# A decoder layer with 64 experts: remainders of the down weights on VectorE, four experts' raw weights held

**Profile.** The page is one execution under the profiler, slowest core; times in us unless marked ns, Lnnn a source line. Parts: engine busy times, 40 slices in busy tenths (PEclk is TensorE's granted clock), DMA queues, the critical chain, the costliest instruction groups (busy, mean ns, idle before and its releaser), DMA issues. The chain is left out here.

```text
span 1921.7 us, 30328 instructions
## 1 busy us (share of the span) xinstructions
PE 1530.8 (80%) x10066; PEld 1162.7 (61%) x10066; DVE 1063.2 (55%) x1907; ACT 1028.2 (54%) x1918; POOL 752.1 (39%) x494
## 2 busy tenths in 40 slices
PE   3898988989678888988988952688878888788883
PEld 2676776777564274265266230577777777677773
DVE  4766666676454265256247237766555555555553
ACT  3545554555436836936945930355555555555551
POOL 2444344444200000000000002058888888788875
PEclk9999999999889998988989975589999999999987
DMA  5000000000010020020020010178889898889995
GB/s 195 1 24 12 23 23 13 23 22 8 20 44 1 6 84 1 1 89 1 1 88 1 1 62 0 35 231 233 232 242 239 232 242 229 237 227 241 243 241 79
DMA packets 86096, 188.60 MB, mean 98 GB/s; under 512 B 14505, under 2 KB 14761, under 8 KB 86000
## 3 DMA queue, kind: packets, MB, share of 16 engines
q1 hardware_dynamic: 56752, 117.93, 19.6%
q0 software_dynamic: 28672, 68.33, 15.6%
q10 hardware_dynamic: 576, 0.98, 0.2%
HBM read 143.53 MB, written 46.66 MB: 99 GB/s over the span
## 5 line engine op out<-in xcount | busy, mean ns | idle before, releaser
L1494 POOL DMA_INDIRECT out_dram<-ex_y,target x128 | 240.8, 1882 | 87.0 <-DMA out_dram<-ex_y,target 50.1
L1577 DVE TENSOR_TENSOR ex_wl<-ex_raw,ex_wh 128x1024 fp32r<-128x1024 f32 (+1 forms) x128 | 138.9, 1125 | 221.7 <-ACT ex_wh L1522 221.7
L893 ACT ACTIVATE stage<-xa_ring 128x1024 f32<-128x1024 f32 x256 | 239.0, 1039 | 23.4 <-PE xa_ring L1115 23.4
L793 POOL TENSOR_TENSOR xa_ve<-xa_mv,xa_eps 128x4 f32<-128x4 f32 x8 | 1.6, 202 | 583.6 <-DVE xa_mv L915 583.6
L273 POOL TENSOR_TENSOR sa_prob<-sa_prob,sa_rinv 128x1024 f32<-128x1024 f32 x64 | 121.3, 1896 | 244.8 <-DVE sa_rinv L436 244.8
L331 ACT ACTIVATE sa_prob<-sa_sc_ps,sa_nmax 128x256 f32<-128x256 f32 x256 | 118.0, 473 | 111.1 <-DVE sa_nmax L423 111.1
L1626 PE MATMUL ex_bx<-ident,ex_xg 128*128 128x128 f32 x512 | 79.6, 305 | 116.5 <-DMA ex_xg<-xn,token 116.5
L1479 POOL DMA_INDIRECT ex_xg<-xn,token x128 | 129.4, 1011 | 104.3 <-issue 93.6
L1522 ACT ACTIVATE ex_wh<-ex_raw 128x1024 fp32r<-128x1024 f32 (+1 forms) x128 | 100.7, 834 | 120.0 <-DMA ex_raw<-in_L_ffn_up_proj_dram 116.8
L1485 POOL TENSOR_TENSOR ex_dl<-ex_rawd,ex_dh 128x1024 fp32r<-128x1024 f32 x64 | 155.0, 2422 | 10.6 <-ACT ex_dh L1527 9.2
L1127 PE MATMUL xa_out<-stage,xa_v 128*17 128x512 f32 x1024 | 140.2, 619 | 21.5 <-ACT stage L893 13.1
(11 more groups left out here) (215 smaller groups left out, 4249.0 us busy)
## 6 DMA issues: line engine op xcount, KB each, us to landing
ex_raw<-in_L_ffn_gate_proj_dram SPq DMA_DIRECT2D x64, 384.0 KB, 4.0
ex_raw<-in_L_ffn_up_proj_dram SPq DMA_DIRECT2D x64, 384.0 KB, 5.9
ex_rawd<-in_L_ffn_down_proj_dram SPq DMA_DIRECT2D x64, 256.0 KB, 2.7
ex_rawd<-in_L_ffn_down_proj_dram SPq DMA_DIRECT2D x128, 128.0 KB, 2.9
sa_x<-in_x_dram SPq DMA_DIRECT2D x16, 256.0 KB, 2.6
x<-sa_x SPq DMA_DIRECT2D x16, 256.0 KB, 2.0
stage<-in_ctx_dram SPq DMA_DIRECT2D x16, 256.0 KB, 3.6
stage<-x SPq DMA_DIRECT2D x16, 256.0 KB, 4.5
```

What stands on the lines that cost most here:

```text
L893: act.activation(prob[:, u // 2 % 2, 2 * (u % 2):2 * (u % 2) + 2, :], ring[u % 3][:], ACT.Exp, scale=D2 ** -0.5).then_inc(s_ex[u % 3], 1)
L1494: pool.indirect_dma_start(out=out, out_offset=bass.IndirectOffsetOnAxis(target[:, at:at + 1], 0), in_=y[:, e % RING, j, :], in_offset=None ...
L1577: dve.tensor_tensor(lo, src, hi.bitcast(F32), ALU.subtract).then_inc(s_wl, 1)
```

**Timings so far.**

- time, median of 3 runs (range): 1918.99 us (1910.86 to 1924.21)
- the profiled execution: time, span: 1923.88 us, 1921.7 us
- busy, share of the span: PE, DVE, ACT, POOL: 80%, 55%, 54%, 39%
- experts stage, from 1244 us on: scatters (out_dram), issue to landing, between 1300 and 1890 us: 4.7 / 7.0 / 8.7 us (least, median, most)
- the scatter issued at 1517.88 us: landing, in the chain of waits: 7.41 us
- the last expert's remainder on GpSimd, at 1889.34 us: 2.93 us
- gathers (ex_xg), issue to landing, median: 4.9 us
- wait of TensorE's transposes for gathers, between 1300 and 1890 us: 101.0 us, 51 times

**Task.**

```python
xe = jnp.zeros((E, CAP, d), x.dtype).at[se, pos].set(xf[tok], mode='drop')     # E 64, CAP 256, d 512
h = jax.nn.silu(jnp.einsum('ecd,edi->eci', xe, gate_proj)) * jnp.einsum('ecd,edi->eci', xe, up_proj)   # i 192
ye = jnp.einsum('eci,eid->ecd', h, down_proj)
contrib = jnp.where(valid[:, None], ye[se, posc], 0.0) * flat_w[order][:, None]
out = jnp.zeros((m, d), x.dtype).at[tok].add(contrib)
```

**Modification.** The raw weights and their semaphores move to a class that lives across routing and experts and holds four experts. The first four are loaded in `route`. The last 64 rows of the down weights (128 to 191) are loaded to partitions 0 to 63 alone instead of to both halves. VectorE takes the down weights' remainders, in two operations at the end of a step, and writes the second into partitions 64 to 127 of the rounded part's tile. ScalarE copies the rounded h of the last 64 rows to both halves, and its remainder has a tile of its own.

```diff
-def route(nc, consts, logits, token, target, xn3):
+class ExpertWeights:
+    AHEAD = 4
+    def __init__(self, nc, ctx, w_gate, w_up, w_down):
+        m = Phase(nc, ctx, "ew")
+        self.gate_up, self.down = (w_gate, w_up), w_down
+        self.raw = m.sb("raw", [P, self.AHEAD, 2, C, I])
+        self.rawd = m.sb("rawd", [P, self.AHEAD, 2, D])
+        self.ld_w = [m.sem(f"ld_w{i}") for i in range(self.AHEAD)]
+        self.ld_d = [m.sem(f"ld_d{i}") for i in range(self.AHEAD)]
+        ctx.callback(m.clear)
...
+    def load_gate_up(self, sp, e, i):
+        for n, w in enumerate(self.gate_up):
+            sp.dma_start(self.raw[:, i, n].rearrange("p c f -> p (c f)"),
+                         self.expert(w, e).rearrange("a (p c) f -> p (a c f)", c=C)).then_inc(self.ld_w[i], 16)
+    def load_down(self, sp, e, i):
+        w, rest = self.expert(self.down, e), I - P
+        sp.dma_start(self.rawd[:, i, 0, :], w[:, 0:P, :].rearrange("a p d -> (a p) d")).then_inc(self.ld_d[i], 16)
+        sp.dma_start(self.rawd[0:rest, i, 1, :], w[:, P:I, :].rearrange("a p d -> (a p) d")).then_inc(self.ld_d[i], 16)
+def route(nc, consts, logits, token, target, xn3, weights_of):
...
             sp.dma_start(k_sb[:], consts).then_inc(ld, 16)
+            for e in range(weights_of.AHEAD):
+                weights_of.load_gate_up(sp, e, e)
+                weights_of.load_down(sp, e, e)
...
-def experts(nc, ident, token, target, xn3, w_gate, w_up, w_down, out):
+def experts(nc, ident, token, target, xn3, weights_of, out):
...
-        raw = m.sb("raw", [P, 2, 2, C, I])
-        rawd = m.sb("rawd", [P, 2, 2, D])
+        raw, rawd, ld_w, ld_d = weights_of.raw, weights_of.rawd, weights_of.ld_w, weights_of.ld_d
-        dl = m.sb("dl", [P, 2, 2, D], F32R)
+        dl = m.sb("dl", [P, 2, D], F32R)
-        hl = m.sb("hl", [P, 2, CAP], F32R)
+        hl = m.sb("hl", [P, 2, 2, CAP], F32R)
...
-        ROUNDS = (E - 2) // RING
+        ROUNDS = (E - RING - 1) // RING
...
         def _(sp):
-            def load(e, i, r):
-                wait(sp, s_wl, 2 * e - 2)
-                for n, w in enumerate((w_gate, w_up)):
-                    sp.dma_start(raw[:, i, n].rearrange("p c f -> p (c f)"), expert(w, e).rearrange("a (p c) f -> p (a c f)", c=C)).then_inc(ld_w[i], 16)
-                wait(sp, s_dl, e - 1)
-                w = expert(w_down, e)
-                sp.dma_start(rawd[:, i, 0, :], w[:, 0:P, :].rearrange("a p d -> (a p) d")).then_inc(ld_d[i], 16)
-                for rows in (slice(0, R), slice(R, P)):
-                    sp.dma_start(rawd[rows, i, 1, :], w[:, P:I, :].rearrange("a p d -> (a p) d")).then_inc(ld_d[i], 16)
             def step(e, k, r):
-                if not isinstance(e, int) or e < E - 2:
-                    load(e + 2, k % 2, 2 * r + k // 2 + 1)
+                if not isinstance(e, int) or e < E - RING:
+                    wait(sp, s_wl, 2 * e + 2)
+                    weights_of.load_gate_up(sp, e + RING, k)
+                    wait(sp, s_dl, DL * e + DL)
+                    weights_of.load_down(sp, e + RING, k)
...
         def _(pool):
-            def low(e):
-                pool.wait_ge(s_dh, START + e + 1)
-                pool.tensor_tensor(dl[:, e % 2], rawd[:, e % 2], dh[:, e % 2].bitcast(F32), ALU.subtract).then_inc(s_dl, 1)
...
-                low(e)
...
         def _(act):
...
-                act.wait_ge(ld_d[i], 48 * (r + 1))
+                act.wait_ge(ld_d[k], 32 * (r + 1))
                 wait(act, s_dn, 2 * e - 2)
-                act.activation(dh[:, i], rawd[:, i], ACT.Copy).then_inc(s_dh, 1)
+                act.activation(dh[:, i, 0], rawd[:, k, 0], ACT.Copy).then_inc(s_dh, 1)
+                act.activation(dh[0:R, i, 1], rawd[0:R, k, 1], ACT.Copy).then_inc(s_dh, 1)
...
                 act.activation(hh[0:R, i, 1], h[0:R, i, 1], ACT.Copy).then_inc(s_hh, 1)
+                act.activation(hh[R:2 * R, i, 1], h[0:R, i, 1], ACT.Copy).then_inc(s_hh, 1)
...
         def _(dve):
...
+            def down_weights(e, i, k):
+                dve.wait_ge(s_dh, START + 2 * e + 1)
+                dve.tensor_tensor(dl[:, i], rawd[:, k, 0], dh[:, i, 0].bitcast(F32), ALU.subtract).then_inc(s_dl, 1)
+                dve.wait_ge(s_dh, START + 2 * e + 2)
+                dve.tensor_tensor(dh[R:2 * R, i, 1], rawd[0:R, k, 1], dh[0:R, i, 1].bitcast(F32),
+                                  ALU.subtract).then_inc(s_dl, 1)
...
-                dve.tensor_tensor(hh[R:2 * R, i, 1], h[0:R, i, 1], hh[0:R, i, 1].bitcast(F32), ALU.subtract).then_inc(s_hl, 1)
+                dve.tensor_tensor(hl[0:R, i, 1], h[0:R, i, 1], hh[0:R, i, 1].bitcast(F32), ALU.subtract).then_inc(s_hl, 1)
...
                     store(e - 1, (k - 1) % RING, r - (k == 0))
+                if ahead:
+                    down_weights(e + 1, 1 - i, (k + 1) % RING)
...
             def down(e, i):
-                pe.wait_ge(s_dl, START + e + 1)
+                pe.wait_ge(s_dl, START + 2 * e + 2)
+                pe.wait_ge(s_hh, START + 3 * e + 3)
                 pe.wait_ge(s_hl, START + 2 * e + 2)
...
                     pe.matmul(by[j][:], hh[:, i, 1, at], dh[:, i, 1], start=False, stop=False)
-                    pe.matmul(by[j][:], hh[:, i, 1, at], dl[:, i, 1], start=False, stop=True).then_inc(s_dn, 1)
+                    pe.matmul(by[j][:], hl[0:R, i, 1, at], dh[0:R, i, 1], start=False, stop=True).then_inc(s_dn, 1)
```

More of the change, by code:

```diff
@@ L1183, in _, with expert @@
             batches(pe, boundary, middle)
-def route(nc, consts, logits, token, target, xn3):
+class ExpertWeights:
[8 more added lines that the diff above has]
+        ctx.callback(m.clear)
+    def expert(self, a, e):
+        return a[e:e + 1] if isinstance(e, int) else a[bass.ds(e, 1)]
+    def load_gate_up(self, sp, e, i):
[7 more added lines that the diff above has]
+def route(nc, consts, logits, token, target, xn3, weights_of):
     NONE = E * CAP
@@ L1371, in _ @@
             dve.wait_ge(s_slot, 2)
-def experts(nc, ident, token, target, xn3, w_gate, w_up, w_down, out):
+def experts(nc, ident, token, target, xn3, weights_of, out):
     R = I - P
-    RING = 4
+    RING, DL = weights_of.AHEAD, 2
     with ExitStack() as ctx:
         m = Phase(nc, ctx, "ex")
-        raw = m.sb("raw", [P, 2, 2, C, I])
-        rawd = m.sb("rawd", [P, 2, 2, D])
+        raw, rawd, ld_w, ld_d = weights_of.raw, weights_of.rawd, weights_of.ld_w, weights_of.ld_d
         wh = m.sb("wh", [P, 2, C, 3, P], F32R)
@@ L1397, in experts @@
         by = [m.ps(f"by{i}", [P, D]) for i in range(2)]
-        ld_w = [m.sem(f"ld_w{i}") for i in range(2)]
-        ld_d = [m.sem(f"ld_d{i}") for i in range(2)]
         ld_g = [m.sem(f"ld_g{k}") for k in range(RING)]
@@ L1438, in gate_of @@
             return slice(D + e, D + e + 1) if isinstance(e, int) else bass.ds(e + D, 1)
-        def expert(a, e):
-            return a[e:e + 1] if isinstance(e, int) else a[bass.ds(e, 1)]
         block = m.main_block()
@@ L1446, in _ @@
         def _(sp):
-            def load(e, i, r):
-                wait(sp, s_wl, 2 * e - 2)
-                for n, w in enumerate((w_gate, w_up)):
-                    sp.dma_start(raw[:, i, n].rearrange("p c f -> p (c f)"), expert(w, e).rearrange("a (p c) f -> p (a c f)", c=C)).then_inc(ld_w[i], 16)
-                wait(sp, s_dl, e - 1)
-                w = expert(w_down, e)
-                sp.dma_start(rawd[:, i, 0, :], w[:, 0:P, :].rearrange("a p d -> (a p) d")).then_inc(ld_d[i], 16)
-                for rows in (slice(0, R), slice(R, P)):
-                    sp.dma_start(rawd[rows, i, 1, :], w[:, P:I, :].rearrange("a p d -> (a p) d")).then_inc(ld_d[i], 16)
-            def step(e, k, r):
-                if not isinstance(e, int) or e < E - 2:
-                    load(e + 2, k % 2, 2 * r + k // 2 + 1)
-            def first():
-                load(0, 0, 0)
-                load(1, 1, 0)
+            def step(e, k, r):
+                if not isinstance(e, int) or e < E - RING:
[3 more added lines that the diff above has]
+                    weights_of.load_down(sp, e + RING, k)
             def last():
@@ L1467, in last @@
                     sp.wait_ge(st_y[k], 16 * CT * E // RING)
-            loop(sp, first, step, last)
+            loop(sp, lambda: None, step, last)
         @block.gpsimd
@@ L1508, in _, with weight_parts @@
             add(E - 1)
-        def weight_parts(i):
-            both = raw[:, i].rearrange("p n c f -> p c n f")
+        def weight_parts(i, k):
+            both = raw[:, k].rearrange("p n c f -> p c n f")
             yield both[:, :, :, 0:P], wh[:, i, :, 0:2, :], wl[:, i, :, 0:2, :]
@@ L1517, in _, with weights, down_weights @@
         def _(act):
-            def weights(e, i, r):
-                act.wait_ge(ld_w[i], 32 * (r + 1))
+            def weights(e, i, k, r):
+                act.wait_ge(ld_w[k], 32 * (r + 1))
                 wait(act, s_gu, e - 1)
-                for src, hi, _ in weight_parts(i):
```

(46 more changed lines are left out.)

**After the run.** New time over old: 0.9722, so faster.

The changed kernel takes 1865.03 us (median of 4 runs, 1857.71 to 1871.40), the kernel before 1918.86 us on the same chip: a ratio of 0.9722, with a 95% interval of 0.9664 to 0.9779, 54 us. The profiled execution has a span of 1857.3 us.

The account below looks back on a forecast made before the run. GpSimd and its chain of scatters were taken to bound the experts stage. 28 us from the period, about 5 from the preload and 2.9 at the end, less about 1 for semaphores, gave 35 us: 1884 us, range 1856 to 1910.

Parts of the forecast that it names:

- What bounds the stage: Experts stage: GpSimd's work, some 9.4 us per expert, and its chain of scatters together set about 10.05 us per expert.
- The whole 2.4 us is not gained, since the scatters stay: Experts stage: 2.42 us per expert leave GpSimd, but the remaining chain of scatters keeps part of that from being gained.
- The size of that saving: 0.45 us per expert, 28 us in all: Experts stage: the time per expert falls to 9.6 us, 0.45 us less, times 63: 28 us.
- Fewer bytes let scatters land 0.4 us sooner: Experts stage transfers: 128 of 1,280 KB of weights per expert go, estimated to shorten landing by 0.4 us.
- Another 0.3 us because loads no longer start at the first scatter: Scatter chain in the experts stage: another 0.3 us less per expert because loads start away from the first scatter.
- Five us from the preload: Start of experts: loading four experts in routing brings the first product, at 1258.05, forward by about 5 us.
- 2.9 us at the end: End of the experts stage: 2.9 us of remainder go.
- One more clearing of semaphores, 1 us: A cost of the change: one more clearing of semaphores adds about 1 us.
- The other side: no shorter landing, 10 us per expert, 1911 us: Strongest opposing case: scatters land no sooner, 10 us per expert, only start and end gained, 1911 us; 0.26 for within 1%.

**Why the prediction was right, and where a term was too small.**

The main cause of the 54 us is that the down weights' remainders left GpSimd, which also issues the gathers and scatters: this part alone (with the layout that it needs: two roundings and one more copy on ScalarE), loads and buffers as before, took 1880.98 us against 1920.04 us before, 39 us. Loading rows 128 to 191 once instead of twice gives the rest: with the second load put back the changed kernel took 1881.07 us, 16 us longer (1865.03 us without it). That time in GpSimd's queue costs by itself is shown by a kernel that keeps the change and gives GpSimd 1.91 us of useless work per expert: it took 34 us longer (1898.85 us), though a part of that can come from VectorE, which this work slows.

Per expert, with the remainders alone moved, the time from one first scatter to the next fell from 10.06 to 9.51 us. Of these 0.55 us, 0.40 lie in the first scatter's own preparation on GpSimd (2.25 to 1.85 us) and only 0.13 in the gap from the second scatter to the next first one (7.49 to 7.36 us), where landings took the remainder's place.

The forecast was 1884 us (1856 to 1910), 35 us faster; 54 us came.

- **What bounds the stage.** The prediction said that GpSimd's queue and the chain of scatters set the period together. Right: before, the chain of the experts goes through landings for 35% and otherwise mostly through GpSimd. With the remainders put back on GpSimd no scatter waited for a landing between 1300 and 1820 us, and the kernel took 1940.6 us; with them gone it waits for a landing at nearly every expert (151 us between 1300 and 1830 us).
- **The whole 2.4 us is not gained, since the scatters stay.** Right: the period fell by 0.9 us, from 10.06 to 9.16, and 64% of the path is now landing.
- **The size of that saving: 0.45 us per expert, 28 us in all.** This is the term that was too small. From the start of the first scatter to the start of the last there are 628.5 us before and 572.9 after in the profiled executions, 55.6 us less. The prediction set up the chain of scatters that would remain as 10.4 us, from a median landing of 7.0 us plus 0.9, 2.2 and 0.3 us, all read while GpSimd still did the remainder. That is longer than the whole period that it was to explain (10.06 us), and less 0.4 and 0.3 us it gives 9.7, where 9.6 was taken. With the remainder moved and nothing else, that chain measured 9.51 us: 7.36 us from the second scatter to the next first one (7.9 predicted), 1.85 us for the first scatter (2.2), 0.30. Durations read while two things took turns at setting the period were taken as those of the chain that would be left alone.
- **Fewer bytes let scatters land 0.4 us sooner.** About right: with the second load put back the period was 9.52 us, without it 9.16 and 9.13; by the 16 us of the medians it is 0.25 us. The Trainium skill says in DMA: Bandwidth & Descriptors, section SWDGE vs HWDGE vs iDMA, that each DMA engine alternates between the queues of ordinary loads and those fed by GpSimd; that a scatter lands sooner when loads carry less agrees with it, 6.07 against 6.54 us per piece of landing that was waited for.
- **Another 0.3 us because loads no longer start at the first scatter.** The size came (2.25 to 1.84 us for the first scatter), the reason did not hold. In the eight kernels' traces, 100 of the first scatters between 1300 and 1810 us had none of VectorE's subtractions with two inputs in SBUF beside them. Each took 1.62 or 1.63 us, though loads of gate or up weights were issued close to 98 of them (from 0.5 us ahead of the scatter to 1.6 us after its start). In the kernel before all 51 first scatters ran for at least 0.8 us beside the subtraction for the gate and up weights, as here the 2.16 us scatter at 1526.21 us:

```profile
...
1525.64 1.82 DVE L1577 TENSOR_TENSOR ex_wl<-ex_raw,ex_wh 128x1024 fp32r<-128x1024 f32 x2 [4.99 <-ACT ex_wh L1522]
1526.21 2.16 POOL L1494 DMA_INDIRECT out_dram<-ex_y,target  x1 [1.72 <-DMA out_dram<-ex_y,target]
...
```

In the changed kernel 21 of 56 did. So the long first scatters go with VectorE's work at that moment and not with the loads; no run changes this alone, so it is read from the traces and not proven.
- **Five us from the preload.** Too large: the first product comes about 2.5 us sooner after the first gather, and without the preload the kernel took 1865.06 us, the same.
- **2.9 us at the end.** Not gained: in the last experts a period is about 7.9 us before and after, set by landings of about 5.2 us, and the last remainder on GpSimd ran inside such a wait.
- **One more clearing of semaphores, 1 us.** No run shows this term by itself. From the start of the last scatter to the end of the span there are 9.5 us before and 10.1 us after, with the last landing among them.
- **The other side: no shorter landing, 10 us per expert, 1911 us.** It did not come, as GpSimd's remainder was itself what lengthened the path. By how much the landings themselves shorten once the remainder is gone is not settled: the chain shows only those that were waited for, 25 before with 7.19 us on average, 48 with the remainders alone moved with 6.49 us.

**What to carry to other kernels.**

An engine that issues dependent transfers should do little else: its work adds to the period each time the transfers have landed before it is done, even where its busy share leaves room. To size the gain, don't set up the chain that remains from durations read while the old bound was active; read them from a stretch where the old bound is absent, as here the last experts without loads (7.9 us), and forecast between that floor and the present period. Look too at what runs beside an instruction whose length you carry over: here the same scatter took 1.62 us to prepare or 2.25. Fewer bytes can shorten such a chain even where the transfers have room (236 GB/s here, where 250 were reached).

**What the runs showed of the hardware.**

A subtraction on GpSimd slows some of VectorE's operations and not others. The groups of the kernel with extra work on GpSimd, between 1300 and 1820 us:

```profile
...
L1510 POOL DMA_INDIRECT out_dram<-ex_y,target x107 | 192.3, 1798 | 81.7 <-DMA out_dram<-ex_y,target 48.8 <-issue 25.5 <-DVE ex_y L1625 7.4
...
L1596 DVE TENSOR_TENSOR ex_wl<-ew_raw,ex_wh 128x1024 fp32r<-128x1024 f32 x108 | 114.3, 1099 | 9.0 <-ACT ex_wh L1539 7.6 <-issue 0.3
...
L1501 POOL TENSOR_TENSOR ex_pad<-ex_pad 128x1024 f32<-128x1024 f32 x53 | 101.0, 1906 | 1.3
...
L1600 DVE TENSOR_TENSOR ex_dl<-ew_rawd,ex_dh 128x512 fp32r<-128x512 f32 x54 | 78.9, 1460 | 0.0
L1609 DVE TENSOR_TENSOR ex_xl<-ex_bx,ex_xh 128x512 fp32r<-128x512 f32 x106 | 68.9, 687 | 26.0 <-ACT ex_xh L1550 23.7 <-issue 0.8
...
L1602 DVE TENSOR_TENSOR ex_dh<-ew_rawd,ex_dh 64x512 fp32r<-64x512 f32 x54 | 52.4, 970 | 1.7
...
```

Beside a 1.91 us subtraction on GpSimd per expert, VectorE's operations with both inputs in SBUF take 1460 ns instead of 684 (ex_dl), 970 instead of 685 (ex_dh) and 1099 instead of 956 (ex_wl, which took 1134 ns in the kernel before). These means mix two cases: 28 of the 54 ex_dl did not run beside GpSimd's subtraction and took 0.68 us, the other 26 took 2.30 us on average. GpSimd's subtraction took 1.90 to 1.92 us either way. The operation that reads one input from PSUM (ex_xl) stays at 687 ns, but it hardly ever ran at the same time, so it shows nothing. One that did is ex_h, which also reads one input from PSUM: in the kernel with the remainders back on GpSimd it ran beside GpSimd's subtraction 38 times and took at most 0.43 us, its usual time, as in this pair:

```profile
...
1418.45 1.59 POOL L1502 TENSOR_TENSOR ex_dh<-ew_rawd,ex_dh 64x512 fp32r<-64x512 f32 x1
...
1418.84 0.41 DVE L1608 TENSOR_TENSOR ex_h<-ex_ba,ex_sg 128x256 f32<-128x256 f32 x1
...
```

At the end of the kernel before, a pair with two inputs in SBUF met:

```profile
...
1889.05 3.50 DVE L1593 TENSOR_TENSOR ex_hh<-ex_h,ex_hh 64x256 fp32r<-64x256 f32 x1
1889.34 2.93 POOL L1485 TENSOR_TENSOR ex_dl<-ex_rawd,ex_dh 128x1024 fp32r<-128x1024 f32 x1
...
```

A subtraction of VectorE that takes 0.42 us elsewhere took 3.50 us and ended at 1892.55 us, 0.28 us after GpSimd's, which took 2.93 instead of 2.42 us. The Trainium skill says in SBUF — State Buffer, section Who interferes with whom: "A DVE instruction with two SBUF inputs contends with a GpSimd instruction that reads SBUF". These runs agree with it. So moving the remainder gave VectorE 1.37 us of work per expert, where about 1.2 us were predicted, and took about 0.36 us off it again (two ex_wl operations, 1134 to 956 ns).

Preparing a scatter on GpSimd also takes longer beside VectorE's subtraction for the gate and up weights: first scatters with at least 0.8 us of it, or of another subtraction with two inputs in SBUF, beside them took 1.90 to 2.25 us on average in each of the eight traces, those with none 1.62 us. The overlap alone doesn't decide it, as the short subtractions for h did nothing to the second scatters: 42 of these in the kernel before ran beside them for over 0.3 us and took at most 1.58 us.
